# First attention's last stage moved from GpSimd to VectorE, and the residual's rows sent by transfers instead of matmuls

## The diff under test

The edits at first attention's end: VectorE does the last shift of stage 6 and the low parts of stages 5 and 6; GpSimd's block for them is gone, and GpSimd splits weight piece 11 in its loop, ahead of that end, instead of after it. In second attention one ring tile, not four, is opened ahead of the fills, and there are 24 fills instead of 14. In the last block the 64 residual matmuls are gone. The three `x_tok` tiles lie in the accumulator banks, are all made ahead of `probs_t`, and ScalarE copies them unscaled as well (`h_rows`). During expert 1, ScalarE issues eight transfers of these rows to `res`, where VectorE adds the scattered rows to them at the end. VectorE's routing works once over all six groups instead of once over four and once over two, reads `probs_t` in PSUM, and takes the ninth value by one reduction; the values go through a tile of their own, `value_t`. Ten fills are added around `probs_t`.

```diff
@@ order of the tiles
     add("act", "x_tok", 1)
+    add("act", "x_tok", 2)
     add("dve", "probs_t")
-    add("act", "x_tok", 2)
     add("dve", "rank_t")
+    add("dve", "value_t")
+IN_ACC.update({("x_tok", g): g for g in range(3)})
-FILL2 = 14
+FILL2 = 24
+FILL3 = 6
@@ TensorE, second attention
-            p = [open_tile("pv2", qd) for qd in range(4)]
+            p = [open_tile("pv2", 0)]
             for _ in range(FILL2):
                 mm(p[0][:, 320:512], constb("ident"), constb("select")[:, 0:192], start=True, stop=True)
+            p += [open_tile("pv2", qd) for qd in range(1, 4)]
@@ TensorE, routing
-            tokens_of(0)
-            tokens_of(1)
-            residual(0)
+            for g2 in range(3):
+                tokens_of(g2)
+            keep_busy(4, four[3])
...
-            tokens_of(2)
+            keep_busy(FILL3, four[3])
             p = open_tile("rank_t")
-            residual(1)
...
-            residual(2)
+            p = open_tile("value_t")
+            pe.wait_ge(dve_evac, evacuated("probs_t"))
+            mm(p[0:GMAX, 0:128], pt[:, 0:GMAX], ident, start=True, stop=True).then_inc(tiles_filled, 1)
             first = open_tile("gather", 0)
...
-            residual(3)
             pe.wait_ge(pickw_done, 1)
...
-                              y_tok[0:72, b, :], start=False, stop=True, skip_group_check=True)
+                              y_tok[0:72, b, :], start=True, stop=True)
@@ ScalarE
+            for g in range(6):
+                r = GRP[g][1]
+                A(h_rows[0:r, g, :], bank("x_tok", g // 2)[0:r, D * (g % 2):D * (g % 2) + D],
+                  ACT.Copy).then_inc(rows_copied, 1)
...
+                if e == 1:
+                    act.wait_ge(rows_copied, 6)
+                    for g in (0, 1, 4):
+                        t0, r = GRP[g]
+                        for i in range(r // S):
+                            b = t0 // S + i
+                            t, at = b % 2, D * (b // 2)
+                            out_rows = res.rearrange("p k (q n) -> p (k q) n", q=2)[64 * t:64 * t + S]
+                            step = 2 if g < 2 else 1
+                            nc.scalar.dma_start(out_rows[:, b // 2:b // 2 + 5:4, :],
+                                                h_rows[S * i:S * i + S, g:g + step + 1:step, :]).then_inc(rows_moved, 16)
+            act.wait_ge(rows_moved, 16 * B // 2)
@@ VectorE, first attention's end
+            def low0(l):
+                dve.wait_ge(og_hi_done, l + 1)
+                mine = slice(T * (l % 2), T * (l % 2) + T)
+                V.tensor_tensor(act_lo[:, mine], osb[l % 2], act_hi[:, mine].bitcast(F32),
+                                ALU.subtract).then_inc(og_lo_done, 1)
...
+            low0(l - 2)
             group_moments(l)
+            dve.wait_ge(gn_scaled, l)
+            V.tensor_tensor(o, o, gshift[(l - 1) % 2].unsqueeze(2).to_broadcast([128, B, S]),
+                            ALU.add).then_inc(gn_shifted, 1)
...
+            low0(l - 1)
@@ VectorE, routing (one of some ten pairs, the ninth value, the end)
-            for r, a, b in both:
-                last = V.tensor_reduce(psum3[0:r, a:b, 0], pwork[0:r, a:b, :], AXX, ALU.add)
+            last = V.tensor_reduce(psum3[0:GMAX, :, 0], pwork[0:GMAX, :, :], AXX, ALU.add)
...
-            settle(V.max(out=next8, in_=rest8))
-            dve.wait_ge(ninth_set, 1)
-            settle(V.tensor_copy(ninth[:, 0:1], next8[:, 0:1]))
+            settle(V.tensor_reduce(ninth[:, 0:1], rest8, AXX, ALU.max))
...
-                V.tensor_copy(res[:, k, :], four[k][:, :]).then_inc(res_done, 1)
+                V.tensor_tensor(res[:, k, :], four[k][:, :], res[:, k, :], ALU.add).then_inc(res_done, 1)
@@ GpSimd
                 for n in SPLITS0[c]:
-                    if c < C0 - 1:
-                        split(n)
+                    split(n)
...
-            l = C0 - 2
-            pool.wait_ge(gn_scaled, l + 1)
-            o = osb[l % 2].rearrange("p (b s) -> p b s", s=S)
-            G.tensor_tensor(o, o, gshift[l % 2].unsqueeze(2).to_broadcast([128, B, S]), ALU.add).then_inc(gn_shifted, 1)
-            for l in (C0 - 3, C0 - 2):
-                pool.wait_ge(og_hi_done, l + 1)
-                mine = slice(T * (l % 2), T * (l % 2) + T)
-                G.tensor_tensor(act_lo[:, mine], osb[l % 2], act_hi[:, mine].bitcast(F32),
-                                ALU.subtract).then_inc(og_lo_done, 1)
-            for n in SPLITS0[C0 - 1]:
-                split(n)
```

More of the change, by code:

```diff
@@ L423, in build @@
         x_tok = y_tok.rearrange("p b n -> p (b n)")[:, 0:6 * D].rearrange("p (g n) -> p g n", g=6)
+        h_rows = y_tok.rearrange("p b n -> p (b n)")[:, 6 * D:12 * D].rearrange("p (g n) -> p g n", g=6)
         y_t = cut(KC * B * E3 * CAP, "p (k b e c) -> p k b e c", k=KC, b=B, e=E3)
@@ L428, in build @@
         res = pick_space.rearrange("p (k n) -> p k n", k=4)
-        top8, next8, ninth = (cut(8) for _ in range(3))
+        top8, ninth = (cut(8) for _ in range(2))
+        cut(8)
         rest8, rest9, taken, slot = (cut(S) for _ in range(4))
@@ L543, in build @@
         res_done = sem("res_done")
+        rows_copied = sem("rows_copied")
+        rows_moved = sem("rows_moved")
         def filled(*name):
@@ L1161, in _ @@
                             last.then_inc(out2_filled, 1)
[L1163 to L1171, removed]
             route, meansq = open_tile("route"), open_tile("meansq3")
+            for p in (route, meansq):
+                mm(p[:, 4 * RC:6 * RC], constb("ident"), constb("select")[:, 0:2 * RC], start=True, stop=True)
             pe.wait_ge(dve_evac, evacuated("fro"))
@@ L1211, in _ @@
             last.then_inc(tiles_filled, 1)
-            tokens_of(2)
+            keep_busy(FILL3, four[3])
             p = open_tile("rank_t")
-            residual(1)
-            pe.wait_ge(dve_evac, evacuated("probs_t"))
-            mm(p[0:GMAX, 0:128], pt[:, 0:GMAX], ident, start=True, stop=True)
             mm(p[0:GMAX, 128:256], constb("ident")[0:GMAX, 0:GMAX], constb("other_image")[0:GMAX, :],
-               start=False, stop=True, skip_group_check=True)
+               start=True, stop=True, skip_group_check=True)
             pe.wait_ge(rank_done, 1)
@@ L1228, in _ @@
                 t0, r = GRP[g]
-                pe.wait_ge(pick_done, t0 // HT + 1)
+                if t0 < HT:
+                    pe.wait_ge(pick_done, 1)
+                else:
+                    pe.wait_ge(dve_evac, evacuated("rank_t"))
                 p = open_tile("gather", g) if g else first
@@ L1288, in scattered @@
                     last = mm(four[k][64 * t:64 * t + 64, D * p:D * p + D], scatter_t[0:72, b * S:b * S + 64],
-                              y_tok[0:72, b, :], start=False, stop=True, skip_group_check=True)
+                              y_tok[0:72, b, :], start=True, stop=True)
                 if p:
                     last.then_inc(res_filled, 1)
+            pe.wait_ge(rows_copied, 6)
             pe.wait_ge(act_evac, evacuated("scatter_t", 1))
@@ L1640, in _ @@
             act.wait_ge(shifted3, 1)
-            for r, a, b in ((GMAX, 0, 4), (76, 4, 6)):
-                last = A(pwork[0:r, a:b, :], pwork[0:r, a:b, :], ACT.Exp)
-            last.then_inc(exp3_done, 1)
+            A(pwork[0:GMAX], pwork[0:GMAX], ACT.Exp).then_inc(exp3_done, 1)
             act.wait_ge(offset3_done, 1)
@@ L2134, in _ @@
             dve.wait_ge(tiles_filled, filled("route"))
-            by_group = lambda p, a, b: p[:, a * RC:b * RC].rearrange("p (g n) -> p g n", n=RC)
+            by_group = lambda p: p[0:GMAX, 0:6 * RC].rearrange("p (g n) -> p g n", n=RC)
             p = bank("route")
-            for r, a, b in both:
-                last = V.tensor_reduce(psum3[0:r, a:b, 0], by_group(p[0:r], a, b)[:, :, 0:E3], AXX, ALU.max)
+            last = V.tensor_reduce(psum3[0:GMAX, :, 0], by_group(p)[:, :, 0:E3], AXX, ALU.max)
             settle(last)
[L2140 to L2144, removed]
+            V.tensor_tensor(pwork[0:GMAX, :, :], by_group(p)[:, :, 0:E3],
+                            psum3[0:GMAX, :, :].to_broadcast([GMAX, 6, E3]), ALU.subtract)
+            last = V.tensor_copy(mean3[0:GMAX], by_group(p)[:, :, E3])
             last.then_inc(dve_evac, 1)
@@ L2147, in _ @@
             dve.wait_ge(ninth_set, 1)
-            for r, a, b in both:
-                last = V.tensor_tensor(offset3[0:r, a:b], mean3[0:r, a:b], mean3[0:r, a:b], ALU.mult)
+            last = V.tensor_tensor(offset3[0:GMAX], mean3[0:GMAX], mean3[0:GMAX], ALU.mult)
             settle(last)
             dve.wait_ge(tiles_filled, filled("meansq3"))
-            for r, a, b in both:
-                last = V.tensor_tensor(var3[0:r, a:b], by_group(bank("meansq3")[0:r], a, b)[:, :, 0],
-                                       offset3[0:r, a:b], ALU.subtract)
+            last = V.tensor_tensor(var3[0:GMAX], by_group(bank("meansq3"))[:, :, 0],
+                                   offset3[0:GMAX], ALU.subtract)
```

(46 more changed lines are left out.)

## The computation

```python
h = tok(x)                                       # patches, class tokens, positions
h = h + attn0(layernorm(h))                      # 16 heads of 64, silu(q) silu(k) with a decay, no softmax:
    o = einsum('bhij,bhjd->bhid', attn, v)
    o = (o - mean) / sqrt(var + EPS)             # over one image and one head
    o = o * gn_w + gn_b
    return einsum('bsd,dm->bsm', o * sigmoid(x @ Wg), Wo)
h = h + ffn0(layernorm(h))                       # value and output experts, causal softmax
h = h + attn1(layernorm(h))                      # 16 heads of 16, attention over the batch
h = h + moe(layernorm(h)):
    probs = softmax(einsum('bsd,ed->bse', x, choice_w))
    G, I = top_k(swapaxes(probs, -1, -2), 9)     # each of 8 experts takes 9 tokens of each image
    h_ = silu(einsum('bekd,edf->bekf', x[I], w1))
    out = zeros.at[b_idx, I].add(G * einsum('bekf,efd->bekd', h_, w2))
```

## Where the time went without the edit

| What | Value |
|---|---|
| median of three runs | 413.68 us (413.22 to 413.84) |
| profiled execution | 415.8 us, its span 413.5 us |
| busy share of the span | TensorE 94%, VectorE 68%, ScalarE 47%, GpSimd 20% |
| TensorE's share of the chain that ended last | 82%; VectorE 8%, ScalarE 4%, "issue" 3%, GpSimd 2% |
| granted TensorE clock, mean | 0.991 |
| a VectorE pass over 128x608 at first attention's end (L1884, L1888) | 0.79 and 0.78 us |
| first attention's low part of stage 5 or 6 on GpSimd (L2290) | 1.47 and 1.69 us |
| one output projection of a stage (12 matmuls, L744 to L746) | 1.7 us |
| routing on VectorE, L2190 to L2202 (the first is a 0.28 us copy) | 358.44 to 360.77 us |
| pick's two halves on VectorE (L2208) | 1.42 us from 361.33 us |
| gather on TensorE (L1234) | 362.32 to 366.43 us |
| first expert matmul (L1259), end of the last output copy (L2230) | 369.65 and 411.05 us |

### Profiler output for the unedited kernel

The page is one execution under the profiler, slowest core; times in us unless marked ns, Lnnn a source line. Parts: engine busy times, 40 slices in busy tenths (PEclk is TensorE's granted clock), DMA queues, the critical chain, the costliest instruction groups (busy, mean ns, idle before and its releaser), DMA issues.

```text
span 413.5 us, 8856 instructions
## 1 busy us (share of the span) xinstructions
PE 387.8 (94%) x3524; PEld 338.0 (82%) x3524; DVE 281.1 (68%) x572; ACT 193.8 (47%) x449; POOL 82.5 (20%) x57
## 2 busy tenths in 40 slices
PE   8999889999999789999999999998899979899996
PEld 5677788888888458889989999998895867799993
DVE  0496367857797987769984997799598686540112
ACT  1487676446777447761424354135305553422123
POOL 0344054606663512410000002000000040020000
PEclk9999999999999999999999999999899998999999
DMA  8916210100110010694442366265100000006812
GB/s 292 355 45 204 77 52 0 52 2 26 53 52 28 1 51 8 188 287 136 123 118 81 88 188 183 52 188 205 44 2 0 3 3 5 2 2 197 267 46 101
DMA packets 15401, 39.37 MB, mean 95 GB/s; under 512 B 2617, under 2 KB 3769, under 8 KB 15233
## 3 DMA queue, kind: packets, MB, share of 16 engines
q1 hardware_dynamic: 13776, 37.58, 29.0%
q10 hardware_dynamic: 1584, 1.23, 0.9%
HBM read 37.60 MB, written 1.20 MB: 94 GB/s over the span
## 4 chain that ended last, share of the span: by engine, by line
PE 82%; DVE 8%; ACT 4%; issue 3%; POOL 2%; DVEq 0%; ACTq 0%
PE ring L744 11%; PE ring L745 9%; PE ring L746 9%; PE acc L744 5%; PE acc L745 5%; PE acc L746 5%; PE ring L1259 4%; PE ring L1270 4%; PE ring L734 3%; PE ring L873 2%; PE acc L679 2%; PE ring L802 2%; ACT region_x L1443 2%; PE ring L995 1%; POOL w_lo L2257 1%
## 5 line engine op out<-in xcount | busy, mean ns | idle before, releaser
L744 PE MATMUL ring<-hn_hi,w_hi 128*128 128x304 f32 x256 | 82.0, 320 | 2.0 <-POOL w_lo L2257 1.6
L745 PE MATMUL ring<-hn_lo,w_hi 128*128 128x304 f32 x256 | 77.3, 302 | 0.0
L746 PE MATMUL ring<-hn_hi,w_lo 128*128 128x304 f32 x256 | 76.9, 301 | 0.0
L744 PE MATMUL acc<-act_hl,w_hi 128*128 128x304 f32 x160 | 49.9, 312 | 4.2 <-POOL act_hl L2290 2.4
L744 PEld LDWEIGHTS ring<-hn_hi,w_hi 128*128 128x128 f32 x256 | 48.2, 188 | 6.8 <-POOL w_lo L2257 1.9
L745 PE MATMUL acc<-act_hl,w_hi 128*128 128x304 f32 x160 | 48.7, 305 | 0.0
L746 PE MATMUL acc<-act_hl,w_lo 128*128 128x304 f32 x160 | 48.4, 303 | 0.0
L745 PEld LDWEIGHTS ring<-hn_lo,w_hi 128*128 128x128 f32 x256 | 48.1, 188 | 0.0
L746 PEld LDWEIGHTS ring<-hn_hi,w_lo 128*128 128x128 f32 x256 | 48.2, 188 | 0.0
L2257 POOL TENSOR_TENSOR w_lo<-raw,w_hi 128x1024 fp32r<-128x1024 f32 (+1 forms) x16 | 36.6, 2297 | 43.7 <-ACT w_hi L1369 43.6
L1997 DVE TENSOR_TENSOR act_hl<-region_x 128x1216 fp32r<-128x1216 f32 x32 | 44.8, 1418 | 0.3
(11 more groups left out here) (309 smaller groups left out, 771.4 us busy)
## 6 DMA issues: line engine op xcount, KB each, us to landing
raw<-in_pieces SPq DMA_DIRECT2D x26, 512.0 KB, 4.0
region_x<-onehot_rows SPq DMA_DIRECT2D x56, 152.0 KB, 4.0
region_x<-in_mlp SPq DMA_DIRECT2D x9, 512.0 KB, 4.6
raw<-in_mlp SPq DMA_DIRECT2D x7, 512.0 KB, 3.9
region_x<-in_patches SPq DMA_DIRECT2D x6, 288.0 KB, 5.4
csb<-in_csb SPq DMA_DIRECT2D x1, 1514.0 KB, 13.6
raw<-in_pieces SPq DMA_DIRECT2D x4, 256.0 KB, 3.1
out<-region_x SPq DMA_DIRECT2D x4, 256.0 KB, 2.0
```

The costliest lines, as they stand in the source:

```text
L744: mm(out, w[0][cols_w], x[0][cols_x], start=start, stop=False)
L745: mm(out, w[0][cols_w], x[1][cols_x], start=False, stop=False)
L746: return mm(out, w[1][cols_w], x[0][cols_x], start=False, stop=stop)
```

## Forecast, written ahead of the run

TensorE was taken to bound the kernel nearly everywhere, waiting at three places where the change acts. First attention's end -1.2, second attention's fill +1.4 and routing -2.2 summed to -2.0 us: 411.6 us, range 409.0 to 412.9.

## On the chip

New time over old: 1.0241, so slower.

The change made the kernel slower: 423.88 us (423.26 to 424.43, four runs) against 413.76 us for the kernel before beside it, a ratio of 1.0241 (95% interval 1.0223 to 1.0260). The forecast was 411.6 us, within 409.0 to 412.9.

What follows compares the result with a forecast made beforehand.

Steps and rivals of the forecast that it cites:

- The transfers: Experts: transfers on ScalarE's queue have 28 us to land, and their issue fits its 2.5 us gaps; no cost in the sum.
- The way to the slower side: Fill costs 1.4 us, eight issues stall experts 2 us, contention eats first attention's gain: about 414.9 us; slower given 0.06.
- First attention's end: With GpSimd silent, VectorE regains its losses and output projections end 1.5 us sooner; split takes back 0.3: net -1.2 us.
- The fill: Second attention: ten more fills at 0.144 us cost +1.4 us if TensorE's stall ahead stays, the likeliest case.
- Routing: Before the experts: two residual blocks leave TensorE's chain and VectorE loses 0.9 us of small work; together -2.2 us.

## Review

### Why the prediction was wrong

**The transfers: the step that failed.** The prediction said that the transfers of the residual's rows on ScalarE's queue had 28 us to land and that their issue fitted ScalarE's gaps of 2.5 us; it set their cost at nothing. This is the main cause of the outcome, 423.88 us against 413.76: the eight issues held ScalarE for 15.72 us, TensorE stood 9.47 us for ScalarE's Silu and then ran at half clock until 389.9 us, and the experts took 43.2 us instead of 31.5. With the transfers left out the kernel took 412.4 us beside 414.2 for the kernel before, and the experts 31.5 us.

Two things had to meet. Each transfer of 38 rows was carried by two DMA engines only (two completion packets for each transfer, and two of 16 engines busy once the experts' weight loads were through), and all eight were issued in one go: five issues took 0.64 to 0.84 us each, and the sixth was held for 7.8 us. Taking away either was enough: with 48 rows, spread over 16 engines, the same burst held ScalarE for 6.3 us and the kernel took 413.15 us; with one transfer behind each expert, still over two engines, every issue took 0.64 to 0.81 us and the experts 31.8 us. The weight loads that share the engines aren't the cause by themselves, since both these kernels had them too. But beside them the transfers moved more slowly. In the profile of the change ScalarE's queue had from 374 to 380 us, beside the weight loads (packets, MB, share of 16 engines):

```profile
q10 hardware_dynamic: 123, 0.12, 7.7%
```

and from 380 to 391.4 us, when the loads were nearly through:

```profile
q10 hardware_dynamic: 385, 0.38, 10.3%
```

That is 20 packets a microsecond and then 34. The sixth issue was let go at 381.16 us, just behind the loads; the last two took 1.7 and 2.4 us without them. So the loads probably lengthened the hold; by how much no run shows, as none had the burst without them. How many pieces the queue takes before it holds was not measured.

The transfers had time enough to land; what had none was the engine that issued them, since ScalarE's activations stand behind its issues in one stream. The durations of single issues could have warned: in the trace of before, issues of other transfers on ScalarE take 0.46 to 0.63 us (3.6 to 6.6 us), so eight are an estimated 3.7 to 5.0 us even if none is held, and never fitted one gap of 2.5 us. The way to the slower side that the prediction named, issues that stall the experts, was the right one, but priced at 2 us instead of 11.7.

**First attention's end: right where the clock stays up.** Moving GpSimd's last shift and low parts to VectorE was forecast to give -1.2 us and measured -1.0 in the profile of the change (14.42 against 15.41 us). With GpSimd silent the two small operations fell from 1.18 and 1.39 to 0.18 us each and the low parts from 3.03 to 0.85 us; TensorE's last projections, back to back, limit what comes of it. GpSimd's weight split, moved ahead, took back 0.9 us on the pass beside it (1.72 against 0.78 us), more than the 0.3 us allowed. The gain isn't safe: in three of the five profiled kernels that have this part of the change, TensorE's clock was halved in these last projections and the same stretch took 15.95 to 15.98 us, 0.5 us more than before. With the transfers spread in time, for one:

```profile
140.00:144.00 4.00, 1.87 (x10) 0.98 0.00 0
144.00:148.00 4.00, 4.00 (x19) 0.59 0.00 0
```

In the profile of the change itself, where the clock stayed up, the same windows read:

```profile
140.00:144.00 4.00, 1.87 (x12) 1.00 0.00 0
144.00:148.00 4.00, 3.89 (x23) 1.00 0.00 0
```

(stretch, length, TensorE's busy time and matmuls, granted clock, DMA share, GB/s). TensorE stands for about half of 140 to 144 us in both. Before the change it was busy for 3.5 of these 4 us, at full clock.

**The fill: right in sign, its price by luck.** Ten more fill matmuls in second attention were forecast to cost +1.4 us, if TensorE's stall ahead of them stayed. At full clock they cost 1.5 us (from the last scores read to the output projection 7.8 us with the change's 24 fills and 6.3 us with the 14 of before put back). In the profile of the change this part of the kernel, up to routing, took 2.0 us more than before, but 1.6 of that was a half clock on the output projection. The stall did stay (1.66 us, against 2.28 before). But ten more fills took 0.8 us and not 1.4: at full clock 24 took 2.14 and 14 took 1.31 us, 0.09 each, and the 0.144 us of before was a rate at a clock that was halved for most of the time:

```profile
341.00:343.00 2.00, 2.00 (x22) 0.59 0.06 12
```

The rest is a second stall behind the fills, 0.33 us with 14 of them and 1.32 with 24. What TensorE waits for in these stalls no trace here shows.

**Routing: right.** Taking the residual's matmuls out of TensorE's chain and joining VectorE's paired operations was forecast to give -2.2 us, and measured -2.1 (17.43 against 19.57 us from the first routing matmul to the first expert matmul). The two blocks of residual matmuls in the chain took 1.02 and 1.03 us, so by themselves they give at most 2.05, 0.15 less than forecast. The block behind the gather was all gain. In the place of the other VectorE's 0.77 us (L2218) and a wait of 0.14 stand in the chain now, and the gain came from the work ahead of it, which became 0.9 us shorter (10.30 against 11.21 us), as much as forecast. Another 0.15 us came behind the gather, where 32 matmuls took 2.05 us instead of 2.20.

Without the transfers the forecast's sum of -2.0 us (from 413.68 us that is 411.7, not the 411.6 written) would have held within the noise: the rest of the change gained 1.8 us, 0.4 to 3.4 by the interval.

### What to carry to other kernels

Price a transfer by what its issue does to the engine that issues it, not only by when it has to land: a burst of issues ahead of work that another engine waits for is a wait on the critical path as soon as one of them is held. Choose the row count of a transfer so that it spreads over many DMA engines (48 rows did, 38 did not), and spread issues over the gaps of the issuing engine.

### What the runs showed of the hardware that was not expected

- A transfer of 38 rows ran on two of the 16 DMA engines, one of 48 rows on all 16: two and 16 completion packets. The larger transfers held ScalarE for less time.
- An issue on ScalarE's queue, 0.64 to 0.84 us for the first five of a burst, took 7.82 us behind them. The Trainium skill (DMA: Bandwidth & Descriptors, "Issuing engines are not separate DMA queues") says that transfers started by different engines run on the same 16 engines and interleave, and that the time to start one is usually small beside the transfer itself. With the transfers spread in time the traces agree: an issue took 0.64 us, and the last transfer landed 5.33 us after its issue. The sixth issue of the burst was the exception.
- The half clock falls on different places in executions of the same stretch. At first attention's end it came in three of the five profiled kernels that have this part of the change and cost about 1.5 us (15.98 against 14.42), which is more than the 1.0 us that the change gains there.
